# A second layer norm made by ScalarE and turned before its modulation, with expert loads spread over the batches

**Profiler page.** One profiled execution on the slowest core, in us unless ns is written; L12 is line 12 of the kernel. 1 busy time (PEld: TensorE's weight loads), 2 busy tenths in 40 slices (PEclk: granted clock), 3 DMA queues, 4 the chain that ended last, 5 costly groups with the idle time before them and its releaser, 6 DMA issues.

```text
span 476.2 us, 11412 instructions
## 1 busy us (share of the span) xinstructions
PE 382.7 (80%) x3872; PEld 285.0 (60%) x3873; DVE 270.0 (57%) x734; ACT 159.4 (33%) x242; POOL 230.0 (48%) x163
## 2 busy tenths in 40 slices
PE   2596579679866887386469985999999999999990
PEld 2354447465646554373336653787888888878870
DVE  4357215944583365656244752667776777677750
ACT  3143024314230252012002112256645665566530
POOL 3023002441855064324315256277777777777762
PEclk9998559977985799566969998899999999999997
DMA  7679910010352025612453494233343334333421
GB/s 242 201 255 372 371 47 28 20 36 1 146 84 76 3 90 123 190 29 88 139 130 67 121 289 110 65 70 68 77 90 68 67 74 81 78 67 74 70 22 22
DMA packets 34814, 50.62 MB, mean 106 GB/s; under 512 B 4932, under 2 KB 21720, under 8 KB 34776
## 3 DMA queue, kind: packets, MB, share of 16 engines
q1 hardware_dynamic: 24536, 36.17, 26.2%
q0 software_dynamic: 8176, 13.65, 13.1%
q10 hardware_dynamic: 2064, 0.28, 0.4%
HBM read 31.93 MB, written 18.16 MB: 105 GB/s over the span
## 4 chain that ended last, share of the span: by engine, by line
PE 58%; DMA 13%; issue 12%; POOL 8%; DVE 3%; ACT 2%; ACTq 1%; SPq 1%; POOLq 0%; DVEq 0%
PE ps L1556 12%; PE ps L1290 8%; PE ps L1537 6%; PE ps L1536 6%; PE ps L1540 5%; DMA out_dram<-wg_s,qd 5%; POOL routed L537 3%; PE ps L1527 3%; PE ps L1548 3%; PE ps L1375 2%; PE ps L1343 2%; DMA routed<-h,idx 2%; DMA gcol<-in_attn_gamma_dram 2%; PE ps L1309 2%; DMA rowbuf<-routed 2%
## 5 line engine op out<-in xcount | busy, mean ns | idle before, releaser
L573 POOL TENSOR_TENSOR w_lo<-we,w_hi 128x1024 fp32r<-128x1024 f32 x30 | 74.9, 2496 | 28.6 <-ACT w_hi L729 26.2
L1556 PE MATMUL ps<-we,qeo 128*128 x312 | 76.3, 388 | 1.3 <-ACT qeo L714 0.8
L1556 PEld LDWEIGHTS ps<-we,qeo 128*128 128x128 f32 x312 | 58.2, 193 | 20.3 <-issue 13.0
L714 ACT COPY qeo<-ps 128x512 f32<-128x512 f32 x39 | 22.9, 587 | 131.4 <-PE ps L1548 131.4
L583 POOL DMA_INDIRECT out_dram<-wg_s,qd x30 | 46.9, 1563 | 28.9 <-DMA out_dram<-wg_s,qd 12.2
L491 POOL TENSOR_TENSOR qd<-parts,qdec 128x512 f32<-128x512 f32 x8 | 9.4, 1186 | 80.0 <-ACT parts L648 60.0
L1527 PE MATMUL ps<-we,xn 128*128 x72 | 39.2, 672 | 2.2 <-DVE xn L1170 2.2
L1200 DVE TENSOR_TENSOR w_halves<-we,w_halves 128x1024 fp32r<-128x1024 f32 x30 | 36.8, 1226 | 7.2 <-ACT w_halves L729 7.2
L537 POOL DMA_INDIRECT routed<-h,idx x32 | 32.2, 1006 | 11.5 <-issue 9.1
L1172 DVE CAST rT_halves<-ps 128x256 fp32r<-128x256 f32 x30 | 12.7, 425 | 39.2 <-PE ps L1522 39.2
L729 ACT CAST w_hi<-we 128x1024 fp32r x30 | 31.6, 1052 | 0.0
(11 more groups left out here) (210 smaller groups left out, 747.9 us busy)
## 6 DMA issues: line engine op xcount, KB each, us to landing
rowbuf<-routed SPq DMA_DIRECT2D x39, 260.5 KB, 2.9
we<-in_ffn_w_kernel_dram SPq DMA_DIRECT2D x16, 512.0 KB, 9.6
we<-in_ffn_wo_kernel_dram SPq DMA_DIRECT2D x8, 512.0 KB, 10.0
routed<-z SPq DMA_DIRECT2D x9, 260.5 KB, 3.8
xs<-in_attn_x_dram SPq DMA_DIRECT2D x4, 512.0 KB, 14.1
h<-gb_dram SPq DMA_DIRECT2D x16, 128.0 KB, 6.6
out_dram<-xs SPq DMA_DIRECT2D x4, 512.0 KB, 7.9
we<-in_wmod_dram SPq DMA_DIRECT2D x1, 1536.0 KB, 7.2
```

What stands on the lines that cost most here:

```text
L573: g.tensor_tensor(w_lo[1], expert_up(e, 1), w_hi[1].bitcast(F32), ALU.subtract)\
L1556: last = mm(down_ps, eit[s % 2][:, k, :], weights(e, 2 * FT * F + k * D, D), start=k == 0, stop=k == KF - 1)
```

**Old kernel.**

| | us |
|---|---|
| median of three runs | 480.71 (478.86 to 481.8) |
| profiled execution: time, span | 477.89, 476.2 |
| TensorE busy | 382.7 (80%) |
| VectorE, GpSimd, ScalarE busy | 270.0, 230.0, 159.4 |
| 0 to 20 us: set-up | TensorE busy 7.75 |
| 20 to 64 us: first batch | TensorE busy 30.54, clock 0.79, DMA share 0.83 |
| 64 to 206 us: the other batches | TensorE busy 109.53 |
| 206 to 298 us: last values, early tiles | TensorE busy 68.82 |
| 298 to 460 us: loop over tiles | TensorE busy 161.59, clock 0.99 |

**Reference program.**

```python
mod = (_silu(L0_c) @ L0_wmod).reshape(L0_c.shape[0], 6, 1, -1)
sa, ca, ga, sb, cb, gb = (mod[:, 0], mod[:, 1], mod[:, 2], mod[:, 3], mod[:, 4], mod[:, 5])
ga = (2 * (ga >= 0) - 1) * jnp.maximum(jnp.abs(ga), 0.25)
gb = (2 * (gb >= 0) - 1) * jnp.maximum(jnp.abs(gb), 0.25)
h = _layernorm(x, axis=-1) * (1 + ca) + sa
x = x + ga * _L0_attn_ref(h, ...)
h = _layernorm(x, axis=-1) * (1 + cb) + sb
x = x + gb * _L0_ffn_ref(h, ...)
```

**Modification.** ScalarE makes the second norm's x-hat (it was VectorE), with its scale and shift from GpSimd, and TensorE turns it as it is. The modulation is applied by ScalarE when it copies the turned features, by columns sbT and cb1T that TensorE makes at set-up; GpSimd modulates the rows for the scatter afterwards. The second statistics follow each half of the output sum. The first norm's statistics are all made in the first batch. The next batch's x-hat is turned between the two halves of the values. Experts are loaded two in each batch, and the last fill of the gate rows goes from behind the second early row load to behind the fifth. The averages of the group norm go one projection later; in the last batch the second gate half is projected after the values. Early row 0 is turned before the last values.

```diff
 # TensorE
+            mod_columns(2, 3)
+            mod_columns(3, 4).then_inc(setup_pe, 1)
...
-                if b:
-                    turn_x(b)
                 wait(pe, front.drains(b, "hT1"))
                 project(b, "q", wq_s, 0)
+                if b == 0:
+
+                    pe.wait_ge(mod2_ready, 2)
+                project(b, "q", wq_s, 1)
...
-                project(b, "q", wq_s, 1)
+                project(b, "k", wk_s, 0)
                 if p >= 0:
                     average_dev(p)
-                project(b, "k", wk_s, 0)
...
-                project(b, "g", wg_s, 1)
...
                 state_parts(b)
+                if not final:
+                    project(b, "g", wg_s, 1)
...
                 values(b, 0)
+                if not final:
+                    turn_x(b + 1)
+                else:
+                    pe.wait_ge(tab_ready, 2)
+                    wait(pe, front.drains(b, f"s1{PAIRS - 1}"))
+                    turn_rows(0, 0)
                 values(b, 1)
...
             def turn_h2(b, tiles=range(FT)):
-                pe.wait_ge(h2_ready, b + 1)
+                pe.wait_ge(h2n_ready, NC * b + NC)
 # GpSimd
+            def second_scale(b):
+                pool.wait_ge(ve2_ready, 2 * b + 2)
...
+                g.tensor_tensor(rs2[:, :], ve2[:, :], mhalf[:, :], ALU.pow).then_inc(rstd2, 1)
+                pool.wait_ge(rstd2, b + 1)
+                g.tensor_tensor(nmr2[:, :], nm2[:, :], rs2[:, :], ALU.mult).then_inc(shift2, 1)
...
             def modulate(b):
...
-                pool.wait_ge(h2n_ready, NC * b + NC)
...
+                pool.wait_ge(sbcb_in, 16 * (b + 1))
+                pool.wait_ge(tail.full, tail.filled(b, "h2T1"))
...
-                decay_q(b, 0)
                 if p >= 0:
                     group_power(p)
+                decay_q(b, 0)
                 decay_q(b, 1)
                 if p >= 1:
                     scatter(p - 1, range(NC))
-                    scatter_done(p - 1)
+                if p >= 0:
+                    second_scale(p)
...
             for i in range(EARLY):
                 add_rows(i, i, first=i == 0)
-                if 2 <= i < 2 + NC:
-                    scatter(B - 1, (i - 2,))
+                if i == 2:
+                    modulate(B - 1)
+                if i in (4, 5):
+                    scatter(B - 1, (2 * i - 8, 2 * i - 7))
 # ScalarE
+            def second_normed(b):
+
+                act.wait_ge(shift2, b + 1)
+                if b:
+                    act.wait_ge(scattered, SCATTERS * b)
+                for t in range(NC):
+                    a.activation(h2[:, t, 0:D], tile_of_x(NC * b + t), ACT.Identity, scale=rs2[:, t:t + 1],
+                                 bias=nmr2[:, t:t + 1]).then_inc(h2n_ready, 1)
...
             act.wait_ge(modT_ready, 2)
-            act.wait_ge(small_in, SMALL)
...
+            features(0)
...
                 keys(b, 1)
+                if p >= 0:
+                    second_normed(p)
                 gate(b, 0)
-                gate(b, 1)
-                if b + 1 < B:
+                if not final:
+                    gate(b, 1)
                     normed(b + 1)
...
+                if not final:
+                    features(b + 1)
                 if p >= 0:
                     top_tanh(p)
 # VectorE
+                    wait(dve, tail.drains(b, n))
+                    for t in range(t0, t0 + 2):
+                        tl.inc(v.bn_stats(st2[:, t, :], tile_of_x(NC * b + t)))
+                norm_moments(tl, st2, mv2, ve2[:, :], nm2[:, :], ve2_ready)
...
-                if p >= 0:
-                    second_stats(p)
...
-                if p >= 0:
-                    second_norm(p)
...
+                gates(b, 0)
                 masks(b, 0)
 # SyncE
-            for e in range(E - 2):
-                load_expert(e)
...
+            for b in range(B):
+                p = b - 1
+                sp.wait_ge(front.full, front.filled(b, "q0"))
...
+                load_expert(2 * b)
+                sp.wait_ge(front.full, front.filled(b, "k0"))
+                load_expert(2 * b + 1)
...
-            sp.wait_ge(state_ready, B)
-            load_expert(E - 2)
...
             for i in range(EARLY):
                 load_rows(i, i)
-                if i == 1:
-                    fill_gb(B - 1)
+                if i == 0:
+                    sp.wait_ge(h2_ready, B - 1)
+                    load_sbcb(B - 1)
                 if i == 2:
                     store_x(B - 1, x2_last)
+                if i == 4:
+                    fill_gb(B - 1)
```

More of the change, by code:

```diff
@@ L60, in front_items @@
     per_batch += [(f"s{u}{j}", "dve") for u in range(SETS) for j in range(PAIRS)]
-    return [(b, n, w) for b in range(B) for n, w in per_batch]
+    g1 = ("g1", "act")
+    last = [x for x in per_batch if x != g1] + [g1]
+    return [(b, n, w) for b in range(B) for n, w in (last if b == B - 1 else per_batch)]
 def tail_items():
@@ L152, in adaln_block @@
         tokid = sb("tokid", [P, B * NC], I32)
-        saT, ca1T = sb("saT", [P, FT, B]), sb("ca1T", [P, FT, B])
-        gsc = sb("gsc", [P, 2, 3 * D])
+        modT = sb("modT", [P, 4, FT, B])
+        saT, ca1T, sbT, cb1T = (modT[:, u, :, :] for u in range(4))
+        ga_bc, sbcb = sb("ga_bc", [P, 2, D]), sb("sbcb", [P, 2 * D])
         dmask = sb("dmask", [P, PAIRS, FT, 2, CH])
@@ L160, in adaln_block @@
         kdec = sb("kdec", [P, H])
-        gch = we[:, E - 2, 4 * D:4 * D + FT * 2 * DH * (NCH - 1)]\
-            .rearrange("p (f d c) -> p f d c", f=FT, c=NCH - 1)
+        gch = sb("gch", [P, FT, 2 * DH, NCH - 1])
+        mhalf = sb("mhalf", [P, NC])
         mv1 = sb("mv1", [P, B * NC, 2])
-        ve1, rs1, nmr1 = sb("ve1", [P, B * NC]), sb("rs1", [P, B * NC]), sb("nmr1", [P, B * NC])
+        ve1, nm1, rs1, nmr1 = (sb(n, [P, B * NC]) for n in ("ve1", "nm1", "rs1", "nmr1"))
         xn = sb("xn", [P, NC, D])
@@ L187, in adaln_block @@
             sb("gt", [P, FT]), sb("gB", [P, FT]))
-        st2, mv2, ve2, rs2 = sb("st2", [P, NC, 6]), sb("mv2", [P, NC, 2]), sb("ve2", [P, NC]), sb("rs2", [P, NC])
+        st2, mv2 = sb("st2", [P, NC, 6]), sb("mv2", [P, NC, 2])
+        ve2, nm2, rs2, nmr2 = (sb(n, [P, NC]) for n in ("ve2", "nm2", "rs2", "nmr2"))
         h2 = sb("h2", [P, NC, ROW])
-        h2T = hT
+        h2T = [hT, hT, qd, hT]
         st1 = st2
@@ L397, in fill_gb @@
             def fill_gb(b):
-                sp.wait_ge(h2_free, b + 1)
+                if b:
+                    sp.wait_ge(scattered, SCATTERS * b)
                 for t in range(NC):
                     sp.dma_start(h2[:, t, GB:ROW], gb_dram[b].partition_broadcast(P)).then_inc(gb_rows, 16)
[L403 to L408, removed]
+            for b in range(B):
+                p = b - 1
+                sp.wait_ge(front.full, front.filled(b, "q0"))
+                if b == B - 1:
+                    sp.wait_ge(gb_out, 16)
+                load_expert(2 * b)
+                sp.wait_ge(front.full, front.filled(b, "k0"))
+                load_expert(2 * b + 1)
+                if p >= 0:
+                    store_x(p, x2_out)
+                    if b + 1 < B:
+                        sp.wait_ge(x1_ready, b)
+                        load_ga(b + 1)
+                    fill_gb(p)
+                    if b < B - 1:
+                        sp.wait_ge(h2_ready, b)
+                        load_sbcb(b)
             def load_rows(i, s):
@@ L477, in _, with first_scale, group_power @@
             g.iota(tile_i[:, :], [[1, N_TILES]], base=0, channel_multiplier=0).then_inc(const_ready, 1)
[L479 to L485, removed]
+            g.memset(mhalf[:, :], -0.5).then_inc(const_ready, 1)
+            def first_scale(b):
+                i = slice(b * NC, (b + 1) * NC)
+                pool.wait_ge(ve1_ready, 2 * b + 2)
+                g.tensor_tensor(rs1[:, i], ve1[:, i], mhalf[:, :], ALU.pow).then_inc(rstd1, 1)
+                pool.wait_ge(rstd1, b + 1)
+                g.tensor_tensor(nmr1[:, i], nm1[:, i], rs1[:, i], ALU.mult).then_inc(shift1, 1)
+            def second_scale(b):
+                pool.wait_ge(ve2_ready, 2 * b + 2)
+                if b:
+                    pool.wait_ge(h2n_ready, NC * b)
+                g.tensor_tensor(rs2[:, :], ve2[:, :], mhalf[:, :], ALU.pow).then_inc(rstd2, 1)
+                pool.wait_ge(rstd2, b + 1)
+                g.tensor_tensor(nmr2[:, :], nm2[:, :], rs2[:, :], ALU.mult).then_inc(shift2, 1)
+            def group_power(b):
+                wait(pool, tail.drains(b, "gn"))
+                g.tensor_tensor(grs[:, :], gve[:, :], mhalf[:, 0:FT], ALU.pow).then_inc(grstd, 1)
             def decay_q(b, ft):
@@ L556, in _ @@
                     scatter(p - 1, range(NC))
-                    scatter_done(p - 1)
+                if p >= 0:
+                    second_scale(p)
                 if b == 0:
+                    for later in range(1, B):
+                        first_scale(later)
```

(139 more changed lines are left out.)

107 lines of the change are left out of this document (52 added, 55 removed).

**Forecast.** The late tiles' loop keeps TensorE full and is untouched, so only the first 298 us can shrink: 480.7 - 4 - 7 - 9 - 11 = 450 us. Predicted 451 us, range 438 to 467 us.

**Outcome.** The edit saved 7.0% of the run time.

| | before | changed |
|---|---|---|
| first comparison, median of four runs | 481.25 us | 448.39 us (444.58 to 454.24) |
| ratio, 95% interval | | 0.9297 (0.9201 to 0.9393) |
| later, on the chip of the last two experiments | 475.08 us | 445.43 us (443.91 to 445.95) |
| ratio, 95% interval | | 0.9376 (0.9328 to 0.9423) |
| profiled execution: time, span | 477.89, 476.2 us | 444.58, 442.9 us |

Executions of one kernel differ by up to some 13 us, the longer ones mostly at a lower granted clock (all loads at once: 454.54 us at 0.92 and 467.77 us at 0.893), so that medians are over all executions, ratios over the fast ones alone, and of the two kernels "all loads at once" and "two queue moves", whose profiled executions were slow ones, only waits are read, and places and lengths in the early tiles, which are the longer for it.

What follows compares the result with a forecast made beforehand.

Steps and rivals of the forecast that it cites:

- Set-up, forecast 4 us: Before the first query: features wait for none of the small loads, queries for one; about 4 us go.
- First batch, forecast 7 us from the spread loads: First attention batch: "issue" stretches, two of 2.79 and 4.43 us, read as instruction fetch behind expert loads; about 7 us go.
- Later batches, forecast 9 us because the modulation leaves the path: Later batches: 10.1 us modulation and 1.7 us feature waits go, gates some 5 us later; 3 us a batch kept.
- the modulation leaves the path because the unmodulated x-hat is turned: Later batches: TensorE's 10.1 us wait in two stops for GpSimd's modulation goes, as TensorE turns unmodulated rows.
- Early tiles, forecast 11 us and the last scatters forward: Nine early expert tiles: row load no longer queued behind the last gate-column fill; its 10.8 us wait goes, about 11 us.
- the last scatters should move forward with it: Early tiles: the last scatters should come earlier along with the about 11 us gained by moving the fill.
- The slower way, 488 us through late scatter landings: Expert loads delay scatter landings; x-hat, gates, scores slip 10 us in two batches: 488 us; 0.04 slower by over 1%.
- the sum, 450 us: Whole kernel: 480.7 us less 4 (set-up), 7 (first batch), 9 (later batches) and 11 (early tiles).

Runs made afterwards that it cites:

- the last two experiments: Kernel before with experts loaded two a batch and last gate-row fill behind the fifth early row load: 451.28 us; the changed kernel again, unaltered: 445.43 us.
- the first two experiments: Changed kernel with its expert loads put back, issued at once: 462.44 us; kernel before with only the expert loads spread: 463.86 us.

**Why the prediction was right in its sum and where its steps missed.**

**The main cause is the order of the transfers.** Two moves in SyncE's list, made alone in the kernel before (experts loaded two in each batch, and the last fill of the gate rows moved from behind the second early row load to behind the fifth), took it from 475.08 to 451.28 us; the whole change measured 445.43 us beside it. That is 23.8 of 29.7 us. Undone one at a time in the changed kernel, which took 445.43 to 448.39 us, each costs 14 to 17 us: 462.44 us with all loads at once, 462.74 us with the fill in its old place (by the ratios 2.3 and 4.1 per cent of the time of the kernel before). To the new orders of TensorE, ScalarE, VectorE and GpSimd the medians leave 5.9 us; the ratios to the kernel before, 0.9413 (0.9319 to 0.9506) and 0.9376 (0.9328 to 0.9423), overlap, so it is not shown that these orders gain anything in sum.

**Set-up, forecast 4 us: right.** The features stopped waiting for the small loads, and the first query came at 18.33 us and not 21.80. In the profiled execution with the fill in its old place, whose set-up is the same, it came at 20.30 us, because the 16 small products ahead of it took 3.58 us and not 1.95; so between 1.5 and 3.5 us are gained.

**First batch, forecast 7 us from the spread loads: right in its cause, too small.** The forecast took idle stretches inside TensorE's runs of matmuls for instruction fetch held up by the expert loads. The stretch gained 13.5 us. The loads spread alone, in the kernel before, gave 8.4 us of it: the stops in TensorE's instruction stream went from 11.3 to 3.6 us (I had counted two of the four stops), TensorE was busy for 29.75 us and not 31.45 with the same matmuls, and 1.05 us of waiting for VectorE's states came up in their place. The other 5.1 us came with the engine orders and with the clock; TensorE was busy for 26.49 us in this stretch of the changed kernel. In the stretch from 30 to 60 us the granted clock was 0.76 before, with TensorE standing still again and again, 0.89 with the loads spread alone, and 0.94 after. The traces tie the stops to the instruction queue: they came every 127 or 128 matmuls, each with a weight load, and in the first batch of both kernels a packet of 16,384 bytes on that queue landed 1.2 to 1.6 us before each stop ended. They cost 0.30 to 0.62 us in the changed kernel with no load beside them, 0.67 to 2.22 us with the loads spread alone (the longest with nothing but the instruction packet on the DMA engines from 50.0 us to its end), and 1.68 to 4.43 us beside the expert loads of the kernel before. That the loads make the stops longer is shown by the first two experiments; that the packets queue behind them is my reading, which no run shows.

**Later batches, forecast 9 us because the modulation leaves the path: right in size, wrong in mechanism.** The stretch from the second batch to the first tile gained 8.7 us. But with the turn put back behind the modulation, and the x-hat (the normed rows before scale and shift) left with ScalarE in its new place, the stretch took 145.5 us against 145.3, and the kernel 446.05 us. The step that failed is "the modulation leaves the path because the unmodulated x-hat is turned". The x-hat now stands ahead of the gates, so the scores wait for ScalarE, 4.10 us in the third batch, and while they wait the modulation has time to end. Waits changed places more than they went: 14.9 us for the modulation, 3.5 for the output rows and 2.6 for the features of the later batches before, 21.0 us in all; 11.7 us for the output rows and 7.0 for the scores after, 18.7 us. Of the 8.7 us, 3.1 came with the spread loads alone; what made the other 5.6 was not tried, so that the size was met by another way is luck.

**Early tiles, forecast 11 us and the last scatters forward: the fill right, the scatters too late.** The fill's wait was real: with the fill put back in the changed kernel, TensorE waited 13.42 us for the third row and the stretch was 14.2 us longer. Yet the stretch gained only 7.0 us. With the queue moves alone in the old engine orders it took 62.5 us, so the new orders gave 7.9 us back here. The step that failed is "the last scatters should move forward with it": counted from the start of the first tile, the last scatter was issued after 70.0 us in the kernel before and after 63.7 us in the changed kernel, 6.3 us sooner and not 11, and TensorE waits 6.40 us for the tenth row behind it. With the two queue moves alone it was issued after 55.9 us. GpSimd's timeline, last scatter of the changed kernel:

```profile
257.77 0.97 POOL L570 DMA_INDIRECT routed<-h,idx  x1 [0.30 <-DVE wg_s L1235]
```

and of the kernel with the two queue moves alone:

```profile
267.86 0.96 POOL L541 DMA_INDIRECT routed<-h,idx  x1 [0.31 <-issue]
```

About half of the 7.9 us goes with the place of the last batch's modulation. GpSimd now makes it between the third and the fourth add, while VectorE computes the ranks that the scatters need. The timelines of GpSimd and of VectorE in the changed kernel:

```profile
230.79 2.76 POOL L539 TENSOR_TENSOR h<-h,sbcb 128x1024 f32<-128x1024 f32 x1
233.63 2.17 POOL L542 TENSOR_TENSOR h<-h,sbcb 128x1024 f32<-128x1024 f32 x1
```

```profile
231.95 1.66 DVE L1081 TENSOR_TENSOR lg<-lg,ebase 128x32 f32<-128x32 f32 x1
...
233.64 2.31 DVE L1083 TENSOR_TENSOR cmb<-oh,lg 128x32 f32<-128x32 f32 x2
```

All four profiled executions with this order have them at 1.65 to 1.68 us and at 2.31 us. For the third batch, with no modulation beside them, the same lines took 0.19 and 0.29 us. In the kernel with the turn behind the modulation GpSimd modulates ahead of the first add: there the two took 0.19 and 0.29 us for the last batch too, the last scatter came 59.8 us after the first tile began, and the stretch took 66.5 us and not 70.3. The rest goes with the scatters' new place, two groups of four behind the fifth and the sixth add: from the end of the ranks to the last scatter it takes 21.4 us, and 18.3 us with the queue moves alone. That place was not tried by itself.

**The slower way, 488 us through late scatter landings, did not come.** In the third batch the last scatter was issued at 111.87 us and landed 5.24 us later, against 4.68 us in the chain of the kernel before. The scores did wait for the gates, by 7.0 us over three batches.

That the sum, 450 us, came so near to the measured 448.39 us is in part luck: the first batch gained 6.5 us more than forecast, the early tiles 4 us less, and the later batches their 9 us by another way. The parts put down here to the engine orders (3.5, 5.1 and 5.6 us gained, 7.9 us lost) are read from different executions; that their sum, 6.3 us, lies near the 5.9 us between the medians proves little.

**What to carry to other kernels.**

Look at what a bulk load runs beside: here seven experts of 1.5 MB (24 loads of 512 KB for eight of them), loaded at once beside hundreds of small matmuls, went with 11.3 us of stops inside the runs of these matmuls, and two experts in each batch with 3.6 us. In a queue that works in order, put a transfer that must wait for something behind those that are needed sooner: with the fill of the gate rows ahead of it, which waited for a landing until 212.90 us, the third row load kept TensorE waiting for 13.42 us. Here that move of a few lines was worth about as much as spreading all the loads. Work moved on one engine can slow another beside it: here two lines of VectorE's ranks took 1.66 and 2.31 us beside GpSimd's modulation, and 0.19 and 0.29 us without it. Look at the length of the neighbour's instructions, and not only at waits. When a wait is to be removed, ask what the engine will then wait for, and test the mechanism by itself: a stretch can gain what was forecast for another reason.

**What the hardware showed unexpectedly.**

The stops lie inside runs of one and the same matmul, with nothing to wait for. In the kernel before they came after 48 + 80, after 32 + 64 + 31 and after 128 matmuls. The DMA engines from 36 to 62 us, before (busy tenths in 40 slices, then the instruction queue's packets, MB and share):

```profile
DMA  9999999999999999999999999999999999999542
...
q8 instruction: 4, 0.07, 1.1%
```

and of the changed kernel from 30 to 50 us, with the GB/s of each slice of 0.5 us:

```profile
DMA  9999999999999751100000010000001000000100
GB/s 406 381 397 393 385 383 383 381 377 397 361 360 352 244 172 59 59 23 16 0 0 0 0 33 0 0 0 0 0 0 33 0 0 0 0 0 0 33 0 0
...
q8 instruction: 5, 0.08, 1.6%
```

The three lone slices of 33 GB/s, from 41.5, 45.0 and 48.5 us, hold one packet of the instruction queue each: 16,384 bytes in 0.5 us. Over the span both kernels have the same line for this queue (packets, MB, share):

```profile
q8 instruction: 26, 0.43, 0.4%
```

The packet records of the traces give one to each of these stops. In the kernel before, packets started at 39.65, 45.92, 52.47 and 58.67 us and took 1.05 to 1.13 us each; TensorE went on at 42.02, 48.42, 54.91 and 61.39 us, 1.2 to 1.6 us after each had landed. In the changed kernel they started at 38.43, 41.83 and 45.24 us and took 0.88 to 0.93 us; TensorE went on at 40.78, 44.15 and 47.45 us, 1.3 to 1.5 us after. So a packet takes nearly as long beside the loads as without them. What differs is the time from the end of one stop to the start of the next packet: 3.8 to 4.1 us before, 1.1 to 1.5 us after. With all loads at once in the changed kernel packets started at 51.45 and 58.06 us, 3.8 and 4.0 us after the stops that ended at 47.66 and 54.06 us. What the packet waits for in this time no trace shows; that it queues behind the loads is my reading.

The matmuls beside the stops were slower too: 64 of the second scores took 2.85 us before and 1.61 us after, a part of the gain that no row of waits shows. It does not take the loads beside them: in the third batch of the kernel before, with no expert load beside them, 64 of the second scores took 2.92 us, and the granted clock was 0.78 there (108 to 160 us).
